# Output projection of an attention block: transposes of tile i-2 inside the products of tile i, last low halves and sums on VectorE

## The diff under test

TensorE's transposes of tile i-2 now stand in the middle of the products of tile i, and those of tile 14 behind the products of tile 15; those of tile 15 stay where they were, in pass 0. ScalarE follows: it copies tile i-2 out ahead of the small square root of tile i (`spread`), and puts the two high halves of a pair on either side of that square root in odd tiles. The high and low halves of the first weight chunk come one tile later. GpSimd makes the low half of the four blocks S4 to B22 for the first six pairs only; for the last two pairs VectorE makes it, and for the last pair VectorE makes all five sums where it made two. `wait_low` counts the low halves accordingly.

```diff
+POOL_PAIRS = UT - 2
+        def wait_low(eng, pairs):
+            wait(eng, x_lo_dve, pairs + max(0, pairs - POOL_PAIRS))
+            wait(eng, x_lo_pool, min(pairs, POOL_PAIRS))
...
                 elif e == 1 and j == 0:
                     pe.wait_ge(zt_out, NT)
-                    pe.wait_ge(x_lo_dve, UT)
+                    pe.wait_ge(x_lo_pool, POOL_PAIRS)
+                    pe.wait_ge(x_lo_dve, 2 * UT - POOL_PAIRS - 1)
                 elif e == 1 and j == 3:
-                    pe.wait_ge(x_lo_pool, UT)
+                    wait_low(pe, UT)
...
             for i in range(NT):
                 wait(pe, y_out, i - 1)
                 for c in range(NC):
+                    if c == NC // 2 and i > 1:
+                        transposes(i - 2)
...
                 last.then_inc(y_mm, 1)
-                if i > 0:
-                    transposes(i - 1)
+            transposes(NT - 2)
...
-            def normalise(i):
+            def spread(i):
                 act.wait_ge(var_ok, i + 1)
                 wait(act, rs_ok, 2 * i - 1)
                 nc.scalar.activation(sd[:, 0:1], ve[:], ACT.Sqrt, bias=EPS).then_inc(std_ok, 1)
+
+            def normalise(i):
                 act.wait_ge(nb_ok, i + 1)
...
             for i in range(NT):
+                if i > 1:
+                    copy_out(i - 2)
+                complete = i > 1 and i % 2 == 1
+                if complete:
+                    x_high(i // 2 - 1, 0)
+                spread(i)
+                if complete:
+                    x_high(i // 2 - 1, 1)
                 normalise(i)
                 if i == NT - 1:
                     keep_m2(0)
                 deviation(i)
-                if i > 0:
-                    copy_out(i - 1)
-                if i > 1 and i % 2 == 0:
-                    x_high(i // 2 - 1, 0)
-                    x_high(i // 2 - 1, 1)
-                if i in (4, 5):
-                    for j in ((0, 1), range(2, N_PROD))[i - 4]:
+                if i in (5, 6):
+                    for j in ((0, 1), range(2, N_PROD))[i - 5]:
                         high(0, j)
             keep_m1(0)
+            copy_out(NT - 2)
             copy_out(NT - 1)
             x_high(UT - 1, 0)
+            x_high(UT - 1, 1)
             gate2(0)
-            x_high(UT - 1, 1)
...
+            x_low(UT - 2, 1)
             part_u(0)
             unpack(1, 0)
             unpack(1, 1)
+            shifted(1, 0)
             x_sums()
-            shifted(1, 0)
             part_w(0, 0)
-            x_low(UT - 1)
             shifted(1, 1)
             scaled(1, 0)
+            x_low(UT - 1)
             unpack(1, 2)
+            x_low(UT - 1, 1)
...
             for p in range(UT - 1):
-                x_sums(p, SUMS)
-                x_low(p)
+                x_sums(p)
+                if p < POOL_PAIRS:
+                    x_low(p)
...
             part_v(0)
-            x_sums(UT - 1, SUMS[2:])
-            x_low(UT - 1)
             gated2(0)
```

More of the change, by code:

```diff
@@ L872, in phase_tail @@
         B12, B11, S1, S3, S4, S6, S7, B22, B21 = range(N_SUM)
+        SUMS = ((S1, B11, B22, ALU.add), (S3, B12, B22, ALU.subtract), (S4, B21, B11, ALU.subtract),
+                (S6, B11, B12, ALU.add), (S7, B21, B22, ALU.add))
         def tile_at(i):
@@ L964, in load_chunk @@
                 elif c == 2:
-                    sp.wait_ge(x_lo_dve, UT)
-                    sp.wait_ge(x_lo_pool, UT)
+                    wait_low(sp, UT)
                 sp.dma_start(gq_of(c)[:, :, 0:2 * n], gu_q.rearrange("(j p) n -> p j n", p=P)[:, :, o:o + 2 * n])\
@@ L1208, in copy_out @@
                 act.wait_ge(zt_mm, i + 1)
-                wait(act, x_lo_dve, p)
-                wait(act, x_lo_pool, p)
+                wait_low(act, p)
                 wait(act, x_hi, 2 * p)
@@ L1221, in x_high @@
                     act.wait_ge(sum_ok, 5 * p + 2 + 3 * part)
-                elif part == 0:
-                    act.wait_ge(dsum_ok, 2)
                 else:
-                    act.wait_ge(sum_ok, 5 * p + 3)
+                    act.wait_ge(dsum_ok, 2 + 3 * part)
                 nc.scalar.activation(x_of(p, a, b, 0), sums[:, a:b, :], ACT.Copy).then_inc(x_hi, 1)
@@ L1232, in high @@
                 if c == 1:
-                    act.wait_ge(x_lo_dve, UT)
-                    act.wait_ge(x_lo_pool, UT)
+                    wait_low(act, UT)
                 nc.scalar.activation(hi, src, ACT.Copy).then_inc(w_hi, 1)
@@ L1353, in statistics, with x_low @@
                 dve.wait_ge(stats, n + 3)
[L1355 to L1358, removed]
+            def x_low(p, part=0):
+                a, b = ((B11, S4), (S4, B21))[part]
+                dve.wait_ge(x_hi, 2 * p + part + 1)
+                nc.vector.tensor_tensor(x_of(p, a, b, 1), sums[:, a:b, :], x_of(p, a, b, 0), ALU.subtract).then_inc(x_lo_dve, 1)
             def x_sums():
                 dve.wait_ge(zt_out, NT)
-                nc.vector.tensor_tensor(sums[:, S1, :], sums[:, B11, :], sums[:, B22, :], ALU.add).then_inc(dsum_ok, 1)
-                nc.vector.tensor_tensor(sums[:, S3, :], sums[:, B12, :], sums[:, B22, :], ALU.subtract).then_inc(dsum_ok, 1)
+                for to, a, b, op in SUMS:
+                    nc.vector.tensor_tensor(sums[:, to, :], sums[:, a, :], sums[:, b, :], op).then_inc(dsum_ok, 1)
             def unpack(c, i):
@@ L1533, in _ @@
                     scaled(0, 3)
+                elif i == 5:
                     low(0, 0)
                     low(0, 1)
-                elif i == 5:
+                elif i == 6:
                     for j in range(2, N_PROD):
                         low(0, j)
+            x_low(UT - 2, 1)
             part_u(0)
@@ L1668, in gated2, with x_sums @@
                 nc.gpsimd.tensor_tensor(t[0:n, :], t[0:n, :], g2[0:n, :], ALU.mult).then_inc(h2_ok, 1)
-            SUMS = ((S1, B11, B22, ALU.add), (S3, B12, B22, ALU.subtract), (S4, B21, B11, ALU.subtract),
-                    (S6, B11, B12, ALU.add), (S7, B21, B22, ALU.add))
-            def x_sums(p, which):
+            def x_sums(p):
                 pool.wait_ge(zt_out, 2 * p + 2)
-                for to, a, b, op in which:
+                for to, a, b, op in SUMS:
                     nc.gpsimd.tensor_tensor(sums[:, to, :], sums[:, a, :], sums[:, b, :], op).then_inc(sum_ok, 1)
```

## The program it belongs to

```python
x = x + layernorm(attention(layernorm(x), Wq, Wk, Wv, Wo))   # x: (2, 1024, 1024) f32
# attention ends with: out = ctx.reshape(b, t, E) @ Wo.T
x = x + layernorm(ffn(layernorm(x), ...))
# ffn: int4 weights, w = (nibble - zero) * scale, groups of 64
#   g = x @ Wg.T;  u = x @ Wu.T;  h = silu(g) * u;  y = h @ Wd.T     # inter = 2752
```

## The kernel as it stood

| what | value |
|---|---|
| the profiled execution's own time | 2491.69 us |
| its span | 2490.0 us |
| TensorE busy over the span | 2312.1 us (93%) |
| VectorE, ScalarE, GpSimd busy over the span | 1345.7, 855.1, 670.6 us |
| first product of the Wo stage begins | 984.71 us |
| first product of pass 0 begins | 1204.98 us |
| a low half of 1536 columns on VectorE (L1357) | 1.75 us |
| a low half of 2048 columns on GpSimd (L1680) | 4.07 us |
| an f32 sum of 1024 columns on VectorE (L1510) | 1.22 us |

### One profiled run, no edit

How to read it: one execution, slowest core, us unless ns; L and a number is a source line. 1 busy time by engine, 2 the same in 40 slices (tenths; PEclk the granted TensorE clock), 3 DMA queues, 4 the chain that set the end, 5 groups by cost and what they waited for, 6 DMA issues and landing times.

```text
span 2490.0 us, 48109 instructions
## 1 busy us (share of the span) xinstructions
PE 2312.1 (93%) x20326; PEld 1278.6 (51%) x20416; DVE 1345.7 (54%) x2051; ACT 855.1 (34%) x1379; POOL 670.6 (27%) x488
## 2 busy tenths in 40 slices
PE   6599869999999996979799999999999999999998
PEld 3255436777777774434344444444444544444443
DVE  5444237667767750765866666666666669200010
ACT  3211104777777774233333333333333322100000
POOL 1433231222222222244433333333333300100000
PEclk9799988999999998989999999999999999999999
DMA  4231131221121112212232332233232276813100
GB/s 169 80 121 42 63 90 70 53 53 39 42 53 47 35 36 62 83 55 83 77 88 57 85 77 61 75 77 82 55 85 64 63 206 138 279 38 125 34 34 34
DMA packets 118390, 193.58 MB, mean 78 GB/s; under 512 B 16352, under 2 KB 83680, under 8 KB 115264
## 3 DMA queue, kind: packets, MB, share of 16 engines
q1 hardware_dynamic: 118176, 190.50, 26.8%
HBM read 139.86 MB, written 50.07 MB: 76 GB/s over the span
## 4 chain that ended last, share of the span: by engine, by line
PE 45%; DVE 2%; SPq 1%; DMA 1%; issue 1%; ACT 0%; DVEq 0%; ACTq 0%
PE d_ps L1113 31%; PE d_ps L1139 14%; SPq L1007 1%; DVE wos L1460 1%; DVE region L1471 1%; DMA d_zn<-in_down_sz 1%; DMA held<-h_rows 0%; SPq L991 0%; DVE wos L1450 0%; DVE wos L1448 0%; DVE wos L1465 0%; DVE d_o_st L1478 0%; SPq L984 0%; DVE region L1638 0%; ACT region L1290 0%
## 5 line engine op out<-in xcount | busy, mean ns | idle before, releaser
L754 DVE TENSOR_REDUCE b_mpart<-b_m 128x4 f32<-128x512 f32 x576 | 357.3, 685 | 176.1 <-PE b_m L644 176.0
L1113 PE MATMUL d_ps<-region,d_wc 128*128 128x512 f16 (+1 forms) x1848 | 404.6, 381 | 12.3 <-ACT wos L1241 8.1
L1113 PE MATMUL d_ps<-region,held 128*128 128x512 f16 (+1 forms) x1848 | 400.7, 379 | 0.0
L700 ACT ACTIVATE region<-b_st,k_score 128x512 f32<-128x512 f32 x576 | 349.6, 697 | 87.6 <-PE b_st L631 86.7
L1113 PEld LDWEIGHTS d_ps<-region,d_wc 128*128 128x128 f16 (+1 forms) x1848 | 185.6, 101 | 228.9 <-issue 18.2
L1113 PEld LDWEIGHTS d_ps<-region,held 128*128 128x128 f16 (+1 forms) x1848 | 185.0, 100 | 213.8
L644 PE MATMUL b_m<-b_kst,b_qst 96*128 96x128 f16 x2304 | 229.6, 225 | 31.4 <-DMA b_kst<-k_rows 20.9
L662 PE MATMUL b_av<-region,held 128*32 128x128 f32 x4608 | 233.7, 275 | 0.0
L662 PE MATMUL b_av<-region,b_ones 128*32 128x128 f32 x4608 | 231.4, 273 | 0.0
L631 PE MATMUL b_st<-b_qst,b_kst 98*128 98x512 f16 x576 | 219.2, 385 | 5.6 <-ACT region L700 5.4
L644 PEld LDWEIGHTS b_m<-b_kst,b_qst 96*128 96x128 f16 x2304 | 173.6, 100 | 86.1 <-DVE b_mpart L754 18.4
(11 more groups left out here) (183 smaller groups left out, 2760.3 us busy)
## 6 DMA issues: line engine op xcount, KB each, us to landing
b_qst<-q_rows SPq DMA_DIRECT2D x48, 256.0 KB, 4.2
wos<-in_gu_sz SPq DMA_DIRECT2D x40, 256.0 KB, 6.7
h_rows<-d_xin SPq DMA_DIRECT2D x40, 256.0 KB, 2.6
h_rows<-d_x SPq DMA_DIRECT2D x40, 256.0 KB, 2.8
d_zn<-in_gu_sz SPq DMA_DIRECT2D x36, 256.0 KB, 6.7
a_xin<-in_x SPq DMA_DIRECT2D x16, 512.0 KB, 6.1
q_rows<-a_rhl SPq DMA_DIRECT2D x64, 128.0 KB
region<-den_rows SPq DMA_DIRECT2D x64, 128.0 KB, 2.7
```

The source lines that it names most:

```text
L700: nc.scalar.activation(p32[:, G % RING, :], ST[G % ST_RING][:], ACT.Exp, scale=K.k_score[:, u // 4:u // 4 + 1]).then_inc(exp_done, 1)
L754: nc.vector.tensor_reduce(mpart[:, :, l, s - base(l)], M[G % M_RING][:].rearrange("p (h c) -> p h c", h=GQ), AX.X, ALU.max).then_inc(m_red, 1)
L1113: last = nc.tensor.matmul(bank(e, j)[0:w, :], wc[c % 2][:, j, a, k, 0:w], K.X[:, 4 * b:4 * b + 4, FACTOR[j], x, k, :], start=(j in OPENS a ...
```

## Timing with the edit

Run time stayed within half a per cent, down by 0.42%.

The changed kernel takes 2480.47 us, the median of five runs (2476.94 to 2483.08), beside 2490.85 us for the kernel before on the same chip: a ratio of 0.9958, with a 95% interval of 0.9943 to 0.9972. It is faster by about 10 us, where 26 us were predicted; 2456 to 2479 us was the range.

What follows compares the result with a forecast made beforehand. The prediction took TensorE, which everything feeds, as the engine standing still: some 36 us of waits and slow clock, less 10 us expected to stay, gave 26 us saved and 2466 us, between 2456 and 2479.

Steps and rivals of the forecast that it cites:

- the old wait and its cure: Wo stage and next two passes: TensorE waited 27.7 us for normalised tiles; later transposes raise the spare time from 2 to about 8 us.
- ScalarE no longer stops ahead of its small square root for GpSimd's sums: Wo stage, ScalarE's order: claimed the square root would no longer be held by GpSimd's sums; no size of its own given.
- The prediction's own way to end slower: ScalarE waits for GpSimd's low half ahead of even copies, holding square root and TensorE's next bank: about 2500 us, chance 0.04.
- 10 us of waits and slow clock left in the stage: Wo stage: some 7 us of TensorE's waits and 3 us of slow clock were expected to stay, out of 36 us.
- the 5 us forecast: TensorE in the stage: of 8 us put down to slow clock after waits, only 3 us were expected to stay.
- nothing gained or lost behind the last tile: Behind the last tile: VectorE's added work, about 7 us, against a last tile normalised some 5 us earlier and GpSimd's slow path ending.
- The rival that fell: Odd tiles: GpSimd's low half stretching VectorE's x1 sum sets the pair; posed for an experiment, some 9 us, no chance given.

## Afterwards

### Why the prediction was right in direction and wrong in size

**What decided.** The change gained 10 us instead of 26 us because ScalarE's new order still has the wide high half of a pair (2048 columns), and with it the wait for GpSimd's five sums, ahead of the x1 activation of the odd tiles. The activation began 4.65 us after its input was ready, TensorE waited 18.1 us for the PSUM buffer that it frees, and pairs of tiles took 25.9 us instead of 22.6 us. With the statement that makes this high half moved behind the activation, and all else as changed, the kernel took 2461.3 us instead of 2480.5 us, and the wait fell to 4.1 us.

**Right: the old wait and its cure.** The prediction said that TensorE lost 27.7 us waiting for normalised tiles, and that half a tile more of products would cover their latency. That wait fell to 6.1 us; with the high half moved, pairs late in the stage ran in 22.62 us without a wait.

**Wrong: "ScalarE no longer stops ahead of its small square root for GpSimd's sums".** This is the step that failed. The prediction looked at the place that the wait left and did not follow the new order to the instruction behind it. Before, in tile 7, an odd one:

```profile
1097.77 0.27 DVE L1496 TENSOR_SCALAR d_ve<-d_mv,k_att 128x1 f32<-128x1 f32 x1
...
1104.18 0.19 ACT L1195 ACTIVATE d_sd<-d_ve 128x1 f32<-128x1 f32 x1
1104.36 4.07 POOL L1680 TENSOR_TENSOR region<-held,region 128x2048 f16<-128x2048 f32 x1 [2.02 <-ACT region L1226]
...
1104.85 3.58 DVE L1504 SCALAR_TENSOR_TENSOR d_nb<-d_mv,d_rs 128x1 f32<-128x1 f32 x1
...
1108.47 1.20 ACT L1198 ACTIVATE d_x<-d_ps,d_nb,d_rs 128x1024 f32<-128x1024 f32 x1 [4.10 <-DVE d_nb L1504]
```

The square root stood 6.1 us behind its input (1098.04 to 1104.18 us), as both high halves came first. The bias row of x1 then took 3.58 us instead of 0.16 us, beside GpSimd's low half, so x1 began 10.4 us behind the input of the square root. In tile 11 of the changed kernel the square root begins 2.0 us behind its input, held by the narrow high half (1536 columns), and x1 begins 4.65 us behind its bias row: 6.7 us of ScalarE's order, where it was 6.1 us, and 7.7 us from the input of the square root to x1. The hold was not removed; it was split, at the same odd tiles, and only the stretched bias row was gained. What the hold cost showed at another place. The later transposes give `zn` more time, but x1 is due when the next tile but one begins, and that date the change does not move. So a wait for `zn` turned into a wait for x1. The prediction's own way to end slower came near: it had ScalarE held ahead of the even copies by GpSimd's low half, and so TensorE's next bank. The held bank came true, through the sums and x1; no copy out of PSUM waited for that low half in the changed kernel's trace.

**Wrong in size: 10 us of waits and slow clock left in the stage.** The waits alone were 24.2 us, where 7 us were forecast. Without the hold of x1 they measured 9.8 us, nearly all of it at tiles 7 and 9, where VectorE's weight preparation stands ahead of the statistics and the normalised rows took 3.35 us beside GpSimd's low half. The clock gave back little as well: TensorE's time in the stage outside these waits, for the same products and transposes, fell from 192.6 to 191.2 us, by 1.4 us of the 5 us forecast, and with the high half moved to 187.1 us, by 5.5 us. So the forecast term would have been about right for an order without the hold.

**Wrong: nothing gained or lost behind the last tile.** Passes 0 and 1 took 50.6 us instead of 53.3 us. With the last low halves and sums put back on GpSimd alone the kernel took 2484.7 us instead of 2480.5 us, and the passes 53.7 us; the intervals of the two ratios overlap, and the stage was 2.6 us shorter in that trace, so the size of this part in the whole time is not sure. The prediction charged VectorE about 7 us for the added work and set against it an earlier last tile and the end of GpSimd's slow path, the second without a figure. Of the waits in these passes, the one for a weight copy of ScalarE fell from 8.1 to 5.4 us. One collision that ended there can be seen: GpSimd's low half had stretched a weight operation from 0.74 to 4.43 us, and on VectorE that low half takes 2.29 us.

**The rival that fell.** GpSimd's low half stretched VectorE's residual sum on x1 from 1.23 to 4.10 us in the odd tiles, which looks like a cause. The Trainium skill, "SBUF — State Buffer", section "Who interferes with whom", says that a VectorE instruction with two SBUF inputs contends with a GpSimd instruction that reads SBUF, and calls the ports that they share an exclusive lock. The trace agrees: beside a low half of 4.07 us the sum took 4.10 us and ended 1.08 us behind its end. But with that low half given to VectorE the kernel took 2480.0 us, no faster, and x1 still stood 4.64 us behind its input. With the order mended as well it took 2463.9 us. In these runs the stretched sum is a symptom without a price of its own; VectorE did take on the low half, about 2.3 us a pair, in its place.

**How the time divides.** With the high half behind x1, the stage and the two passes were 23.5 us shorter in the trace than in the changed kernel's (242.5 for 266.0 us); the two profiled executions differ by 21.7 us and the medians by 19.1 us. Of the 23.5 us 16.7 us are waits; the rest goes with TensorE's clock, whose mean granted share rose from 0.94 to 0.97 in the stage and from 0.90 to 0.93 in the passes.

### What to carry to other kernels

When a wait is moved in the order of an engine that works in order, look at what stands behind it in the new place, and at the date when each of its results is due: here 6.1 us ahead of a square root became 2.0 us ahead of it and 4.65 us ahead of the activation that frees the next PSUM buffer. More slack for one consumer (the transposes) helps only until the next one (the buffer) is due. An instruction that is stretched by another engine is a cause only if the time falls when the stretching is taken away.

### What the runs showed of the hardware

An operation that reads only one tile in SBUF, beside columns of one element a partition, was stretched too: the normalised rows, a subtraction and multiplication of 128x1024 f32, took 3.35 us instead of 0.81 us beside GpSimd's low half of 4.06 us. So was a very small one: in the kernel before, the bias row, one element a partition, took 3.58 us instead of 0.16 us and ended with the GpSimd low half that it ran beside, while a reciprocal and a multiplication of the same size, each with one tile as input, kept 0.16 and 0.21 us beside it. It goes the other way too: GpSimd's five sums took 7.76 us in a tile where VectorE's narrow low half of 1.75 us fell among them, and 6.18 us elsewhere. VectorE's statistics of a tile in PSUM kept their 1.29 us beside those sums.
